# Graph network, layer 0: the copy of the far units' turned rows moves from ScalarE to VectorE

### What does this kernel compute?

```python
row, col = src, dst                       # sorted by dst
h = relu(layernorm(x))
e = concatenate([h[row], h[col]], axis=-1)          # 128 features per edge
e = softplus(e @ W0 + b0)                           # 128 -> 128
e = softplus(e @ W1 + b1)                           # 128 -> 128
e = e @ W2 + b2                                     # 128 -> 64
x = x + segment_sum(e, row, num_segments=50000)
h = relu(layernorm(x))                              # layer 1 goes on from here
z = h + segment_sum(h[src], dst)
x = x + relu(batchnorm(relu(z @ G1 + g1) @ G2 + g2)) + h
```

### What was edited?

The copy of `ps_in` to `in_t` for the three far units leaves ScalarE's list and enters VectorE's, with the same waits and the same signal. In VectorE's list the copy of far unit k stands in the step before that unit's own, behind what is listed there first and ahead of the bias add, where that step has one.

```diff
--- before.py
+++ after.py
@@ -870,6 +870,18 @@
                                 last.then_inc(hot_ready, 1)
                             return body
 
+                        def take_in(i):
+                            k = UNITS[i][1]
+
+                            def body(b, q, turn):
+                                dve.wait_ge(turned, GK * b + k + 1)
+                                if k < 2:
+                                    wait_from(dve, pre1_done, NU * (b - 1) + UNITS.index(("far", k + 1)) + 1)
+                                else:
+                                    wait_from(dve, pre1_done, NU * b + UNITS.index(("far", 0)) + 1)
+                                V.tensor_copy(in_t[(GK * q + k) % 2][:, :], ps_in[:, 0:FW]).then_inc(in_ready, 1)
+                            return body
+
                         def add_bias(k):
                             def body(b, q, turn):
                                 dve.wait_ge(raw_done, NU * b + UNITS.index(("far", k)) + 1)
@@ -975,6 +987,8 @@
                             if is_far(late):
                                 stages.append((LAG - (i - 3) // NU, third(UNITS[late][1])))
                             stages += before[i][1:]
+                            if is_far((i + 1) % NU):
+                                stages.append((LAG - (i + 1) // NU, take_in((i + 1) % NU)))
                             if is_far(pp):
                                 stages.append((LAG - (i - 2) // NU, add_bias(UNITS[pp][1])))
                             stages += behind[i]
@@ -1111,18 +1125,6 @@
                     def _(act):
                         A = nc.scalar.activation
 
-                        def take_in(i):
-                            k = UNITS[i][1]
-
-                            def body(b, q, turn):
-                                act.wait_ge(turned, GK * b + k + 1)
-                                if k < 2:
-                                    wait_from(act, pre1_done, NU * (b - 1) + UNITS.index(("far", k + 1)) + 1)
-                                else:
-                                    wait_from(act, pre1_done, NU * b + UNITS.index(("far", 0)) + 1)
-                                A(in_t[(GK * q + k) % 2][:, :], ps_in[:, 0:FW], ACT.Copy).then_inc(in_ready, 1)
-                            return body
-
                         def exp(i, psum, b_s, pre, read, to, done):
                             def body(b, q, turn):
                                 act.wait_ge(pre, NU * b + i + 1)
@@ -1168,8 +1170,6 @@
                             if i == 0:
                                 out.append((NU * 2, square))
                             out.append((0, ln(i, exp1_done, h1, h1_ready)))
-                            if is_far(unit(-1)):
-                                out.append((-1, take_in(unit(-1))))
                             out.append((1, ln(p, exp2_done, h2, h2_ready)))
                             if i == 0:
                                 out.append((NU * 2, log_variance))
```

### Where does the old version spend its time?

How to read it: one execution, slowest core, us unless ns; L and a number is a source line. 1 busy time by engine, 2 the same in 40 slices (tenths; PEclk the granted TensorE clock), 3 DMA queues, 4 the chain that set the end, 5 groups by cost and what they waited for, 6 DMA issues and landing times. The chain is left out here.

```text
span 1774.5 us, 38847 instructions
## 1 busy us (share of the span) xinstructions
PE 1351.2 (76%) x10949; PEld 990.3 (56%) x10949; DVE 1073.8 (61%) x3556; ACT 949.0 (53%) x2310; POOL 993.0 (56%) x1004
## 2 busy tenths in 40 slices
PE   0066649999999999999999997466676667776665
PEld 0055536777777777777777775344444444444344
DVE  4899965666666676666666766344444444444344
ACT  0099967777777777777777776012222221211244
POOL 1288846545545445455454451777777777777400
PEclk9999999999999999999999999678888887887855
DMA  1267744555455555554555544333333332322179
GB/s 37 55 151 169 163 108 127 127 133 146 120 145 136 130 145 125 134 145 121 145 135 130 146 121 92 81 62 63 63 62 62 62 62 60 62 58 62 21 263 317
DMA packets 435970, 201.68 MB, mean 114 GB/s; under 512 B 382585, under 2 KB 408710, under 8 KB 435866
## 3 DMA queue, kind: packets, MB, share of 16 engines
q1 hardware_dynamic: 343384, 142.00, 31.2%
q0 software_dynamic: 28224, 32.57, 9.7%
q10 hardware_dynamic: 64258, 25.65, 5.3%
HBM read 131.49 MB, written 55.79 MB: 106 GB/s over the span
## 5 line engine op out<-in xcount | busy, mean ns | idle before, releaser
L843 POOL DMA_INDIRECT fast_gathered<-h_table,fast_gather_i x441 | 419.8, 952 | 416.0 <-PE bank L1011 220.3
L1226 POOL DMA_INDIRECT fast_gathered<-h_neighbours_table,far_src x441 | 420.6, 954 | 167.9 <-issue 134.1
L1131 ACT ACTIVATE fast_h<-bank,b_s 128x384 f32<-128x384 f32 (+1 forms) x490 | 299.2, 621 | 150.4 <-PE bank L1038 113.1
L1287 PE MATMUL node_sums<-twice,fast_self_rows 128*64 128x128 f32 x784 | 122.4, 384 | 198.7 <-DMA fast_gathered<-h_neighbours_table,far_src 198.7
L1138 ACT ACTIVATE fast_h<-fast_h 128x384 f32<-128x384 f32 (+1 forms) x490 | 263.8, 558 | 0.0
L1047 PE MATMUL bank<-fast_h,w_s 128*128 128x384 f32 (+1 forms) x490 | 235.3, 562 | 28.0 <-ACT fast_h L1138 28.0
L1318 ACT ACTIVATE fast_z_in<-node_sums 128x512 f32<-128x512 f32 x49 | 29.3, 597 | 420.4 <-PE node_sums L1293 420.4
L1287 PEld LDWEIGHTS node_sums<-twice,fast_self_rows 128*64 128x64 f32 x784 | 105.0, 198 | 236.8 <-issue 231.0
L1293 PE MATMUL node_sums<-fast_hot,fast_gathered 128*64 128x256 f32 (+1 forms) x980 | 212.4, 440 | 0.0
L1272 DVE BATCH_NORM_STATS2 z_stats<-z_t (+1 forms) x48 | 33.3, 694 | 290.8 <-ACT z_t L1329 290.8
L1293 PEld LDWEIGHTS node_sums<-fast_hot,fast_gathered 128*64 128x64 f32 x980 | 139.4, 182 | 61.2 <-issue 36.4
(11 more groups left out here) (242 smaller groups left out, 2948.7 us busy)
## 6 DMA issues: line engine op xcount, KB each, us to landing
fast_local<-local_rows SPq DMA_DIRECT2D x49, 576.0 KB
h_neighbours_table<-fast_h_rows SPq DMA_DIRECT2D x49, 320.0 KB, 6.1
fast_self_rows<-h_neighbours_table SPq DMA_DIRECT2D x49, 320.0 KB, 3.1
h_table<-prep_normed ACTq DMA_DIRECT2D x49, 256.0 KB, 2.8
fast_own_rows<-h_table SPq DMA_DIRECT2D x49, 256.0 KB
fast_own_cols<-h_cols SPq DMA_DIRECT2D x49, 256.0 KB
x_plus_h<-fast_total SPq DMA_DIRECT2D x49, 256.0 KB, 6.6
finish_resid<-x_plus_h SPq DMA_DIRECT2D x49, 256.0 KB, 4.5
```

The lines of the kernel that those rows point to most:

```text
L843: pool.indirect_dma_start(gathered[slot][:, j * D:(j + 1) * D], None, h0_t, bass.IndirectOffsetOnAxis(ap=gather_i[q][:, n:n + 1], axis=0))\
L1131: A(to[at][:, 0:w], psum[:, 0:w], ACT.Exp, bias=b_s[:, :]).then_inc(done, 1)
L1226: pool.indirect_dma_start(gathered[q][:, c * MW:(c + 1) * MW], None, h1_t, bass.IndirectOffsetOnAxis(ap=far_src[:, tile:tile + 1], axis=0))\
L1287: nc.tensor.matmul(banks[6 + q % 2][h * D:(h + 1) * D, k * P:(k + 1) * P], self_rows[q][:, at:at + D], twice[:, :], start=(k == 0), stop=F ...
```

### How fast was the old version?

| | before |
|---|---|
| median of 3 runs | 1774.12 us (1773.2 to 1774.54) |
| profiled execution, its own time | 1776.38 us |
| its span in the profile | 1774.5 us |
| TensorE busy (matmul) | 1351.2 us, 76% |
| VectorE busy | 1073.8 us, 61% |
| ScalarE busy | 949.0 us, 53% |
| GpSimd busy | 993.0 us, 56% |

### What happened to the run time?

The edit hardly moved the run time (+0.37%).

The kernel takes 1780.91 us (median of 6 runs, 1778.26 to 1783.94), against 1774.33 us before on the same chip. That is 6.6 us more; the ratio is 1.0037 with a 95% interval of 1.0024 to 1.0050. The profiled execution took 1780.84 us with a span of 1779.0 us. So the change is slower, as forecast, but by 6.6 us where 16 us were forecast.

What follows compares the result with a forecast made beforehand. The prediction took TensorE to set the pace in layer 0's edge stage, busy 608.89 of 630 us. A delay of 0.37 us in 49 blocks made 18 us at most, taken as 16: 1790 us, range 1775 to 1801.

Steps and rivals of the forecast that it cites:

- The mechanism: Layer 0's edge stage: VectorE's bias add waits behind the first far copy; 3.27 us of work makes the second copy late.
- a weight load of 0.22 us put in front of the late matmul: Layer 1 of far unit 1: the weight load would wait for the late copy too, putting 0.22 us ahead of its matmul.
- the first copy's 0.06 us: Far unit 0: the copy takes 550 ns on VectorE against ScalarE's 0.49 us, so layer 1's matmul comes some 0.06 us later.
- ScalarE's relief: Layer 0's edge stage: the 0.49 us ScalarE loses per copy buys no time by itself, as it stands idle 1.05 us beforehand.
- The third copy: Third far copy of a block: it should find VectorE idle and cost little.
- The strongest way to the other side: Second copy in time, VectorE's quick release ends TensorE's 0.45 us first-copy wait: about 20 us gained, 1754 us; faster 0.09.

### Why the prediction had the right direction and more than twice the size

**The mechanism held.** The first copy of a block is that of far unit 0, the second that of far unit 1. The forecast was that VectorE, being in order, would hold its bias add behind the first far copy, and that the 3.27 us of work behind that copy would make the second far copy late for layer 1. The main cause of the 6.6 us (1774.33 to 1780.91) is just this late second copy. With all three copies left on VectorE and only the first moved behind the bias add and the two operations after it, the kernel took 1775.25 us against 1776.41 us of the kernel before, and a block 16.92 us as before the change. With the second copy moved one 0.60 us operation later, a block took 0.61 us longer still and the kernel 1810.87 us. The forecast 3.74 us from the first copy's start to the second's (0.47 for the first copy's slot and 3.27) was measured as 3.74 us (817.46 to 821.20). For the 0.47 us, and for 0.05 us from the second copy's landing to TensorE's start, the prediction named no row; both came out as taken (817.46 to 817.93, 821.75 to 821.80).

**The step that failed: a weight load of 0.22 us put in front of the late matmul.** The prediction took 0.37 us a block, 18 us in 49 blocks, lowered to 16: some 0.15 us for the late landing and 0.22 us for the load that would then stand alone. The 0.22 us were read from the first far unit, where the load started at 815.08 and the matmul at 815.30. That gap was no load time. Layer 2's matmuls, started at 814.33 and recorded as lasting 1.13 us, were still going through the array, and layer 1's matmul followed 0.97 us after their start. After the change it followed 0.96 us after, though the gap between load and matmul had become 0.12 us (818.07 to 818.19); with only the second and third copy on VectorE the gap was 0.30 us (627.99 to 628.29) and the distance again 0.96 us (627.33 to 628.29). Over some 36 blocks of each of the six traces the gap goes from 0.11 to 0.31 us, and the distance is 0.96 to 0.97 us in every one. The gap is whatever is left until layer 2 is through. Where TensorE really ran dry, with the second copy put one place later, load and matmul were recorded as starting at the same 646.57 us. With the change they start together too, at 821.80 us: the term of 0.22 us was nothing there.

The Trainium skill, TensorE: Matmul & The Clock Gate, section on the array as 16 sub-arrays, says that a matmul can begin before its weight load is complete. The common start at 646.57 agrees with it.

Without that term the prediction's own sum is 818.83 + 0.05 - 818.73 = 0.15 us a block, 49 x 0.15 = 7 us. Measured were 0.18 us in one block and 0.06 us in the next at this matmul, and some 0.02 us more behind it (0.74 us from this matmul to layer 2's next before, 0.76 us after): 0.14 us of a block's length on average. The prediction had read its rows from a block of the first kind and took all 49 to be like it, so that its remaining sum comes so near the average is in part luck.

**A smaller miss: the first copy's 0.06 us.** The copy is indeed longer on VectorE (554 ns against 490 ns on ScalarE), but the forecast that layer 1 of that unit comes later by as much failed: it waits for layer 2 and not for the copy, as the 0.96 and 0.97 us show. With only the first copy on VectorE, ahead of the bias add, the kernel took 1775.97 us against 1776.41 us before (ratio 0.9996, 0.9986 to 1.0005). This miss hid nothing in the sum, since the prediction's 0.37 us was taken at the second copy.

**What held besides.** ScalarE's relief buys no time: its busy time fell by 55 us in a window of 630 us, while its waits for layer 1 of the far units rose from 95.2 to 198.4 us in a window of 700 us. The third copy is free: VectorE waits 1.01 us for it in the trace after. The rival that the bias add, late by its wait behind the copy, would hold up the merge is excluded by the run with only the first copy on VectorE, which has the same late bias add and loses nothing; with the change, too, the merge's last matmul starts 4.36 us after layer 2, against 4.37 us before.

**The strongest way to the other side** had TensorE's 0.45 us wait before layer 1 of far unit 0 end sooner, for about 20 us less. That wait is one of the weight load's queue; the array was at work on layer 2 during it (814.33 to 815.46), and layer 1 kept its 0.96 to 0.97 us from layer 2's start whichever engine copied. So no run gives a sign that a faster copy would have won those 0.45 us.

### What carries over to other kernels?

An operation that waits, put at the head of an in-order engine's list, costs what the ready work behind it makes late: here a copy that is free in itself made the next copy on the same engine late, and three operations moved ahead of it (bias add, normalise, subtraction) undid the loss. Before adding the idle time in front of a weight load to a sum, look whether the matmul engine is still at work on what came before; the test is whether the distance from the previous matmul's start to this one's changes. Relief of an engine that waits for the bottleneck showed up here as a longer wait and not as time.

### What did the runs show of the hardware?

A float32 128x128 weight load, recorded at some 190 ns, cost next to nothing even where its operand came late. Before the change the load of far unit 1 stood at 818.70 and its matmul at 818.73; with the change both are recorded at 821.80, and with the second copy another place later both at 646.57, after TensorE had stood idle for 0.50 us. From this matmul to layer 2's next one the distance was 0.74 us before (818.73 to 819.47) and 0.76 us after (804.64 to 805.40), so only some 0.02 us of the load can show up behind its matmul.
